# Row scaling, up-weight copies and recurrence halves on ScalarE, weight sums on GpSimd, and another order of all engines' work

**Profiler page.** One profiled execution on the slowest core, in us unless ns is written; L12 is line 12 of the kernel. 1 busy time (PEld: TensorE's weight loads), 2 busy tenths in 40 slices (PEclk: granted clock), 3 DMA queues, 4 the chain that ended last, 5 costly groups with the idle time before them and its releaser, 6 DMA issues.

```text
span 902.7 us, 16953 instructions
## 1 busy us (share of the span) xinstructions
PE 823.8 (91%) x5798; PEld 650.7 (72%) x5798; DVE 621.1 (69%) x1697; ACT 385.1 (43%) x673; POOL 352.8 (39%) x350
## 2 busy tenths in 40 slices
PE   3279998999999899999899999999999999999797
PEld 2179997898889898787556657666566688765464
DVE  6454447772877267635999786776996699888852
ACT  1024434432534245432345545455443476754322
POOL 2670034037402570333762232213268500077663
PEclk9999999999999999999999999999999999999999
DMA  9934121014202321322321212111111232143151
GB/s 311 366 103 123 49 68 46 19 34 120 60 13 63 103 80 27 121 70 73 90 71 36 84 38 60 53 44 36 36 59 42 77 90 84 56 138 100 55 172 56
DMA packets 77290, 75.05 MB, mean 83 GB/s; under 512 B 6836, under 2 KB 60372, under 8 KB 77208
## 3 DMA queue, kind: packets, MB, share of 16 engines
q1 hardware_dynamic: 64808, 58.02, 20.9%
q0 software_dynamic: 6144, 12.60, 4.8%
q10 hardware_dynamic: 6256, 3.36, 1.3%
HBM read 52.72 MB, written 21.23 MB: 82 GB/s over the span
## 4 chain that ended last, share of the span: by engine, by line
PE 61%; DVE 17%; POOL 8%; issue 7%; DMA 4%; ACT 2%; DVEq 0%; SPq 0%; POOLq 0%; ACTq 0%
PE pu L980 6%; PE py L1008 6%; PE py L1070 6%; PE pg L980 5%; POOL yk L1473 4%; POOL sorted_x L1462 4%; PE pexp L1140 2%; PE pmax L1115 2%; PE pg L909 2%; PE pmax L1117 2%; PE pexp L1142 2%; PE pu L909 2%; PE pc L1155 2%; PE pg L911 2%; PE pg L910 2%
## 5 line engine op out<-in xcount | busy, mean ns | idle before, releaser
L1486 POOL TENSOR_TENSOR hid<-hid,wbc 128x512 f32<-128x512 f32 x96 | 123.6, 1291 | 209.1 <-DVE hid L1800 185.4
L1688 DVE TENSOR_TENSOR f_hid<-pu,f_gt 128x512 f32<-128x512 f32 x92 | 63.3, 688 | 88.2 <-PE pu L980 74.4
L1288 ACT ACTIVATE f_gt<-pg 128x512 f32<-128x512 f32 x92 | 54.9, 597 | 145.6 <-PE pg L980 145.5
L980 PE MATMUL pu<-xT,w_room 128*128 128x128 f32 x736 | 100.1, 280 | 3.5 <-DVE f_hid L1688 3.0
L980 PE MATMUL pg<-xT,w_room 128*128 128x128 f32 x736 | 100.3, 280 | 0.7 <-ACT xT L1271 0.7
L1008 PE MATMUL py<-wf,f_hid 128*128 x736 | 97.8, 276 | 2.3 <-DVE yb L1695 2.2
L980 PEld LDWEIGHTS pu<-xT,w_room 128*128 128x128 f32 x736 | 91.6, 195 | 8.0 <-issue 7.3
L980 PEld LDWEIGHTS pg<-xT,w_room 128*128 128x128 f32 x736 | 92.2, 196 | 4.5 <-issue 2.6
L1473 POOL DMA_INDIRECT yk<-sorted_y,slots x64 | 63.2, 987 | 80.3 <-DMA sorted_y<-yb 62.5
L1008 PEld LDWEIGHTS py<-wf,f_hid 128*128 128x128 f32 x736 | 90.1, 192 | 3.9 <-issue 3.2
L1462 POOL DMA_INDIRECT sorted_x<-n_tm,slots x64 | 65.0, 1016 | 56.5 <-DVE slots L1656 38.0
(11 more groups left out here) (319 smaller groups left out, 1739.1 us busy)
## 6 DMA issues: line engine op xcount, KB each, us to landing
wbc<-w_scr SPq DMA_DIRECT2D x96, 256.0 KB, 3.2
xb<-sorted_x SPq DMA_DIRECT2D x31, 256.0 KB, 3.0
wf<-in_wf SPq DMA_DIRECT2D x8, 768.0 KB, 13.6
sorted_y<-yb SPq DMA_DIRECT2D x20, 256.0 KB, 2.4
sorted_x<-mpad ACTq DMA_DIRECT2D x2, 1472.0 KB, 24.7
sorted_s<-yb SPq DMA_DIRECT2D x11, 256.0 KB, 2.3
w_in<-in_wg SPq DMA_DIRECT2D x4, 512.0 KB, 11.1
sorted_x<-mpad SPq DMA_DIRECT2D x1, 1536.0 KB, 8.5
```

The costliest lines, as they stand in the source:

```text
L980: last = nc.tensor.matmul(bank[:, f * P:(f + 1) * P], wcur[:, n % 2, k, f * P:(f + 1) * P], of_block(n), start=True, stop=True)
L1288: nc.scalar.activation(f_gt[:, n % 2, :], pg[0][:, :], ACT.Silu).then_inc(f_silud, 1)
L1486: nc.gpsimd.tensor_tensor(hid[:, n % 4, :], hid[:, n % 4, :], wbc[:, n % 4, :], ALU.mult).then_inc(weighted, 1)
L1688: tt(f_hid[:, n % (FLAG + 1), :], pu[0][:, :], f_gt[:, n % 2, :], ALU.mult).then_inc(f_muld, 1)
```

**Starting point.**

- median of 3 runs: 903.43 us (902.79 to 906.99)
- the profiled execution: 904.54 us, span 902.7 us
- granted TensorE clock, mean: 0.991
- PE (matmul) busy: 823.8 us, 91%
- DVE (VectorE) busy: 621.1 us, 69%
- ACT (ScalarE) busy: 385.1 us, 43%
- POOL (GpSimd) busy: 352.8 us, 39%
- chain that ended last: PE 61%, DVE 17%, POOL 8%, issue 7%, DMA 4%, ACT 2%

**Computes.**

```python
x = x + 0.5 * _L0_ffn_ref(_layernorm(x), ...)   # F1: 8 experts, top 2, hidden 512, silu(x Wg) * (x Wu), then Wd
x = x + _L0_attn_ref(_layernorm(x), ...)        # A: h[t] = keep[t] * h[t-1] + input[t], 192 channels
x = x + 0.5 * _L0_ffn_ref(_layernorm(x), ...)   # F2
x = x + 0.5 * _L1_ffn_ref(_layernorm(x), ...)   # G1: 16 experts, top 4 out of 2 of 4 groups, hidden 128
x = x + _L1_attn_ref(_layernorm(x), ...)        # B: 16 heads of 8, ALiBi bias, causal softmax
x = x + 0.5 * _L1_ffn_ref(_layernorm(x), ...)   # S2 (chunks 0, 1) and G2 (chunks 2, 3)

def _layernorm(x, eps=1e-05):
    return (x - mean(x)) / sqrt(var(x) + eps)
```

**Patch.**

`ln_scale` (the last step of the layer norm), `f_wu` (the copy of an expert's up weights) and `rec_half` go from DVE to ACT. For the scaling as one multiply and one add, `ln_rstd` on GpSimd also computes minus the mean times rstd. `s_w`, the sum of the high and low parts of a sparse block's weights, goes from DVE to GpSimd, and its halved bias column is prepared once in `w_split`. Assumed lengths of many pieces and landings and all `FAVOUR` numbers are replaced, and `place` may now choose among pieces that can start up to `NEAR[e]` later than the first. The work of TensorE is unchanged save for the fillers, whose number follows from the order.

```diff
-              g_turn=.5, att_qk=1.1, att_v=.7, att_max=.6, att_shift=.27, att_exp=.6,
-              att_pv=.8, att_gather=.5, att_turn=.21, att_out=.3,
-              s_logits=1.2, s_count=.8, s_wturn=.5, s_b2=.9, s_xturn=.5, s_gate=.89, s_up=.89, s_down=.89)
-ACT_LEN = dict(ln_hi=.6, ln_copy=.6, f_gap=.25, f_xcopy=.6, f_silu=.6, f_wg=.65, rec_gates=.65, rec_keep=.55, g_exp=.3, route_out=.75,
-               g_silu=.69, g_tanh=1.32, g_sum=.6, att_qk_hi=.6, att_exp_out=.85,
+              g_turn=.5, att_qk=1.1, att_v=.7, att_max=.6, att_shift=0.33, att_exp=.6,
+              att_pv=.8, att_gather=.5, att_turn=0.25, att_out=.3,
+              s_logits=1.2, s_count=.8, s_wturn=.5, s_b2=1.2, s_xturn=.5, s_gate=.89, s_up=.89, s_down=.89)
+ACT_LEN = dict(ln_scale=1.25, ln_hi=.6, ln_copy=.6, f_gap=.25, f_xcopy=.6, f_silu=.6, f_wg=.65, rec_half=.55, f_wu=.65, rec_gates=.65, rec_keep=.55, g_exp=.3, route_out=0.95,
+               g_silu=.69, g_tanh=1.36, g_sum=.6, att_qk_hi=.6, att_exp_out=.85,
                att_pv_out=.38, att_turn_out=.27, s_exp=.3, s_wout=.6, s_xcopy=.6, s_tanh=1.7, s_yout=.6)
-POOL_LEN = dict(ln_rstd=1.35, pool_setup=2.5, vpad_clear=1.2, f_scatter=2.55, f_gather=2.55, g_weigh=1.4, bo_add=1.4, s_scatter=2.55, s_gather=2.55)
-DVE_LEN = dict(setup=1., ln_stats=1.25, ln_scale=1.2, ln_lo=.69, f_lg=.2, f_top=.66, f_index=1.65,
-               f_hot=.6, f_gates=.2, f_base=1.1, f_pos=1.3, f_blocks=.9, f_mul=.69, f_wu=.5, f_yout=.69, f_comb=.78,
-               rec_half=.35, rec_value=.8, rec_input=.75, rec_scan=1.35, rec_add=.7, w_split=2.2, wa_split=2.2, aug_split=2.,
-               g_sigmoid=.5, g_groups=1.2, g_choose=1.2, g_top=1.4, g_places=.5, g_weights=1.6,
+POOL_LEN = dict(ln_rstd=1.9, pool_setup=2.5, vpad_clear=1.2, f_scatter=2.53, f_gather=2.53, g_weigh=1.4, bo_add=1.4, s_scatter=2.53, s_gather=2.53, s_w=3.2)
+DVE_LEN = dict(setup=2.1, ln_stats=1.25, ln_lo=.69, f_lg=.2, f_top=.66, f_index=1.65,
+               f_hot=.6, f_gates=.2, f_base=1.1, f_pos=1.3, f_blocks=.9, f_mul=.69, f_yout=.69, f_comb=0.85,
+               rec_value=.8, rec_input=.75, rec_scan=1.35, rec_add=.7, w_split=2.2, wa_split=2.2, aug_split=5.2,
+               g_sigmoid=0.95, g_groups=1.45, g_choose=1.35, g_top=1.45, g_places=.5, g_weights=1.7,
                g_scale=.75, g_mul=.75, g_add=.69, att_qk_split=.75, att_v_out=.56,
                att_max_out=1.1, att_shift_out=.43, att_norm=.6, att_add=.25,
-               s_sigmoid=.6, s_groups=1.7, s_choose=1.6, s_top=2.5, s_hot=1.3, s_base=1.3, s_pos=2.2, s_blocks=2.1,
-               s_weights=1.8, s_badd=.69, s_w=1.7, s_scale=.95, s_mul=.95, s_comb=.78)
+               s_sigmoid=1.5, s_groups=1.7, s_choose=1.6, s_top=2.5, s_hot=1.3, s_base=1.3, s_pos=2.2, s_blocks=2.1,
+               s_weights=1.8, s_badd=.69, s_scale=1.0, s_mul=1.0, s_comb=1.05)
 SP_LEN = dict(f_load=.1, f_store=.1, g_wbc=.1, g_wTm=.1, wa_in=.1, aug_in=.1, out_store=.1, s_zero=.1, s_load=.1, s_store=.1)
 LENGTHS = dict(PE=PE_LEN, ACT=ACT_LEN, POOL=POOL_LEN, DVE=DVE_LEN, SP=SP_LEN)
 ENGINE_OF = {name: e for e, table in LENGTHS.items() for name in table}
 HOP = .25
-LANDING = dict(s_zero=15., s_scatter=1.3, s_load=2.9, s_store=2.4, s_gather=1.5, f_scatter=1.3, f_load=2.9, f_store=2.4, f_gather=1.5, g_wbc=3.1, g_wTm=2.5, route_out=2.5, wa_in=5., aug_in=4.)
+LANDING = dict(s_zero=15., s_scatter=2.53, s_load=2.9, s_store=2.4, s_gather=2.53, f_scatter=2.53, f_load=2.9, f_store=2.4, f_gather=2.53, g_wbc=3.1, g_wTm=2.5, route_out=0.95, wa_in=5., aug_in=4.)
...
-            [(("w_split", q), [("wg",)]) for q in range(4)]]
+            [(("w_split", q), [("wg",), ("f_up", 3 * q + 2)]) for q in range(4)]]
...
-REST = -80
+REST = -28
 FAVOUR = dict(
-    dense={0: 156, 1: -14, 2: -6, 3: -171, 4: -15, 5: -40},
...
-    f_gates={0: 147, 2: -40, 3: -80},
...
+    dense={0: 139, 1: 2, 2: -40, 3: -140, 4: -167, 5: -20},
...
+    f_gates={1: 15, 2: -33, 3: -16},
...
+NEAR = dict(PE=0.19, ACT=0.28, POOL=0, DVE=0.24, SP=0.18)
...
-            soon = min(at for at, _ in heads)
+            soon = min(at for at, _ in heads) + NEAR[e]
             pick.append(max((h for h in heads if h[0] <= soon), key=lambda h: urgent[h[1][1][h[1][2]][0]] + favour(h[1][1][h[1][2]][0])))
...
+            def ln_scale(stage, c):
+                act.wait_ge(ln_rs, nth("ln_rstd", stage, c))
+                for t in range(c * TI, (c + 1) * TI):
+                    last = nc.scalar.activation(n_tm[:, t, :], x[:, t, :], ACT.Identity, bias=minus[:, t:t + 1], scale=rstd[:, t:t + 1])
+                last.then_inc(ln_nrm, 1)
...
             def f_wg(n):
                 m = f_group_of(n)
                 i = n - f_blocks_of(m)[0]
-                if i == 0:
+                if m not in begins:
                     begins[m] = block_begins(act, mybir.EngineType.Activation, m)
                 if n >= 2:
                     act.wait_ge(f_gmm, n - 1)
                 nc.scalar.activation(wcur[:, n % 2, 0, :], w_all[:, bass.ds(begins[m][i], F0)], ACT.Copy).then_inc(f_wgate, 1)
+            def f_wu(n):
+                m = f_group_of(n)
+                if m not in begins:
+                    begins[m] = block_begins(act, mybir.EngineType.Activation, m)
+                if n >= 2:
+                    act.wait_ge(f_umm, n - 1)
+                v = begins[m][n - f_blocks_of(m)[0]]
+                nc.scalar.activation(wcur[:, n % 2, 1, :], w_all[:, bass.ds(v + F0, F0)], ACT.Copy).then_inc(f_wup, 1)
...
+            def rec_half(c, k):
+                act.wait_ge(rec_sig, nth("rec_gates", c, k + 1))
+                tanh = (r_g, r_both[EH - P:P, :])[k]
+                nc.scalar.activation(tanh, tanh, ACT.Copy, bias=0.5, scale=0.5).then_inc(rec_half_done, 1)
...
                 link(nc.gpsimd.tensor_tensor(r, mv[:, c * TI:(c + 1) * TI, 1], const[:, C_EPS:C_EPS + TI], ALU.add))
-                nc.gpsimd.tensor_tensor(r, r, const[:, C_POW:C_POW + TI], ALU.pow).then_inc(ln_rs, 1)
+                link(nc.gpsimd.tensor_tensor(r, r, const[:, C_POW:C_POW + TI], ALU.pow))
+                m = minus[:, c * TI:(c + 1) * TI]
+                link(nc.gpsimd.tensor_tensor(m, mv[:, c * TI:(c + 1) * TI, 0], r, ALU.mult))
+                nc.gpsimd.tensor_tensor(m, none[:, :], m, ALU.subtract).then_inc(ln_rs, 1)
...
+            def s_w(m):
+                i, g, many = s_group(m)
+                if m == 0:
+                    pool.wait_ge(w_split, 4)
+                if g == 0:
+                    pool.wait_ge(s_tm, i + 1)
+                    pool.wait_ge(s_gated, i + 1)
+                values = group_begins(pool, mybir.EngineType.Pool, m, 0)
+                if m >= 2:
+                    pool.wait_ge(s_umm, m - 1)
+                    pool.wait_ge(s_muld, m - 1)
+                for b, v in enumerate(values):
+                    last = nc.gpsimd.tensor_tensor(scur[:, m % 2, b, :], w_hi_all[:, bass.ds(v, SW)], w_lo_all[:, bass.ds(v, SW)], ALU.add)
+                last.then_inc(s_wd, 1)
...
-                for o in (2 * P, 2 * P + 2):
-                    last = nc.vector.tensor_copy(w_in[:, s, o:o + 2], b13[:, :, s].rearrange("p k e -> p e k"))
-                link(last)
+                nc.vector.tensor_copy(w_in[:, s, 2 * P:2 * P + 2], b13[:, :, s].rearrange("p k e -> p e k"))
+                ts(w_in[:, s, 2 * P + 2], b13[:, 0, s], 0.5, None, ALU.mult)
+                link(ts(w_in[:, s, 2 * P + 3], b13[:, 0, s], 0.0, None, ALU.mult))
...
-            def ln_scale(stage, c):
-                dve.wait_ge(ln_rs, nth("ln_rstd", stage, c))
-                dve.wait_ge(ln_mv, nth("ln_stats", stage, c))
-                for t in range(c * TI, (c + 1) * TI):
-                    last = ts(n_tm[:, t, :], x[:, t, :], mv[:, t, 0:1], rstd[:, t:t + 1], ALU.subtract, ALU.mult)
-                last.then_inc(ln_nrm, 1)
...
-            def f_wu(n):
-                m = f_group_of(n)
-                i = n - f_blocks_of(m)[0]
-                if i == 0:
-                    begins[m] = block_begins(dve, mybir.EngineType.DVE, m)
-                if n >= 2:
-                    dve.wait_ge(f_umm, n - 1)
-                nc.vector.tensor_copy(wcur[:, n % 2, 1, :], w_all[:, bass.ds(begins[m][i] + F0, F0)]).then_inc(f_wup, 1)
...
-            def rec_half(c, k):
-                dve.wait_ge(rec_sig, nth("rec_gates", c, k + 1))
-                ts(value[k], value[k], 0.5, 0.5, ALU.mult, ALU.add).then_inc(rec_half_done, 1)
...
-            def s_w(m):
-                i, g, many = s_group(m)
-                if m == 0:
-                    dve.wait_ge(w_split, 4)
-                if g == 0:
-                    dve.wait_ge(s_tm, i + 1)
-                    dve.wait_ge(s_gated, i + 1)
-                values = group_begins(dve, mybir.EngineType.DVE, m, 0)
-                if m >= 2:
-                    dve.wait_ge(s_umm, m - 1)
-                    dve.wait_ge(s_muld, m - 1)
-                for b, v in enumerate(values):
```

(58 more changed lines are left out.)

**Effect.** Change in run time: -0.46%.

| | before | after |
|---|---|---|
| median | 904.38 us (20 runs, 900.3 to 913.44) | 900.93 us (20 runs, 896.76 to 912.98) |
| ratio of the two | | 0.9954, 95% interval 0.9932 to 0.9975 |
| profiled execution, span | 904.54, 902.7 us | 898.19, 896.4 us |
| PE, DVE busy | 823.8, 621.1 us | 814.9, 549.4 us |
| ACT, POOL busy | 385.1, 352.8 us | 471.6, 390.5 us |

The change gains 0.46%, about 4.2 us, where 10.5 us were forecast; the median of 900.93 us lies in the stated range. One of the 20 runs after, 912.98 us at a granted clock of 0.973, counts as slow and is left out of the ratio. The profiled execution after is one of the quicker ones of its kernel (898.2 against a median of 900.9 us), so the two spans stand 6.3 us apart where the typical executions do only about 4.

What follows compares the result with a forecast made beforehand. TensorE was taken to bound the kernel. About 3 us in S2, 2 us in the norms and 5 to 6 us of idle time and fillers gave 903.4 - 10.5 = 893 us, 8 times in 10 between 879 and 906.

Steps and rivals of the forecast that it cites:

- TensorE bounds the kernel and its real work stays: Whole kernel: TensorE busy 823.8 of 902.7 us, real work untouched; gain only from 79 us idle time and filler matmuls.
- About 90 us off VectorE: VectorE gives up 39.1 us of up-weight copies, 29.7 row scaling, 18.0 weight sums and recurrence halves: about 90 of 621 us.
- Up-weight copies on ScalarE at 623 ns, 57 us in all: ScalarE takes the up-weight copies at about 623 ns each, 57 us; little of the removed work is on the path in F1, F2.
- About 30 us of row scaling on ScalarE: ScalarE, 43% busy, takes some 30 us of row scaling besides the copies and ends near 53% busy.
- Relief of VectorE, 3 us in S2 and 2 us in the norms: Where VectorE gates TensorE: about 3 us regained in S2, 2 us in the norms at start and end.
- The contrary case of the prediction: F silus behind copies or scalings, S2 gate matmuls behind slow sums: 0.1 us per 92 F blocks, 0.2 per 12 S2 groups; 915 us.
- That VectorE gates S2: In S2 VectorE is busy 86.5 of 105 us while TensorE misses 6.3 us; about 3 us regained there.
- GpSimd's sums are hidden by two buffers: GpSimd takes 47 weight sums, about 30 us, 2.6 us for a group of four, which two buffers should hide.
- 5 to 6 us from order and fillers: Outside S2 and the norms: 5 to 6 us of idle time and fillers, from shorter VectorE queue and order laid with other lengths.

**Why the prediction had the sign right and the size wrong.**

The forecast was 10.5 us of gain, from 903.4 to 893; the measured gain is 0.46% (0.25 to 0.68), about 4.2 us. That lies just inside the class "within 0.5%", which had a chance of 0.17, and the interval reaches beyond it. The main cause, in one sentence: the moves cost 11 us in the order that was there, and the new order, laid for them, had to win that back before anything was gained. With all pieces moved but the old order kept, the kernel took 915.6 us, 11 us more than before. With the new order but no piece moved it took 926.5 us, 22 us more. Both together take 900.9. So neither half gains by itself; whether an order laid afresh with all pieces at their old homes would have gained the same was not tried, nor were the new lengths, the `FAVOUR` numbers and `NEAR` tried apart.

- **TensorE bounds the kernel and its real work stays: right.** Fillers fell from 304 to 226, and PE busy from 823.8 to 814.9 us.
- **About 90 us off VectorE: right as a sum, less as busy time.** The durations of its operations add to 95 us less, but its busy time fell by 72 us, from 621.1 to 549.4, since operations overlap in the trace.
- **Up-weight copies on ScalarE at 623 ns, 57 us in all: right.** Their worth on the path was small as said. With them alone put back on VectorE in the new order the kernel took 902.7 us, which the interval does not tell from 900.9.
- **About 30 us of row scaling on ScalarE: too low.** It took 39.4 us, 482 ns each against 378 on VectorE. The Trainium skill, ScalarE: Activation LUTs, section "What ACT_TABLE_LOAD costs", gives 186 ns plus 0.833 ns an element, and 93 ns more for each per-partition operand; the estimate by it for 128 elements with scale and bias is 479 ns, and the trace's median of 480 ns agrees.
- **Relief of VectorE, 3 us in S2 and 2 us in the norms: this step failed.** It counted a shorter VectorE queue as a gain of its own, whatever the order, and put the longer way of the norm at nothing. In the old order with all pieces moved except the scaling VectorE was 47 us emptier and the time was 904.4 us, a ratio of 0.999: nothing. Moving the scaling as well cost 1.3%, about 12 us. The norms did not get shorter but longer: GpSimd's part grew from 1.31 to 1.88 us, since it also makes minus the mean times rstd, and the four scalings of a chunk from 1.11 to 1.65. The contrary case of the prediction had named a scaling in front of an awaited activation, and that was seen: ScalarE's way from a weight copy to the next expert's activation grew from 3.5 to 4.9 us. But it was priced at 0.1 us a block in F, not at 0.3 to 2.0 us at six of the norms, and a stretch of half clock behind a wait, some 3 us in the profiled execution, was not priced.
- **That VectorE gates S2 was seen only in the new order.** With the new order and every piece on VectorE, a stretch of S2 that takes 50 us in the kernel after took 59, with VectorE busy 51.6 us of it. With the weight sums alone put back the kernel took 904.8 us, 4.0 us more than after, and with the scaling alone put back 905.0, 5.8 us more by the ratios.
- **GpSimd's sums are hidden by two buffers: the price was near, the hiding held only in part.** They took 33.1 us against about 30. In the kernel after they wait for a free buffer (24.8 us of idle time before them), and no wait of TensorE for them stands in the trace. But in the old order they stood in one list with the 32 scatters that S2 waits for, which then took 54.0 instead of 50.3 us; a lead of 4.8 us over the kernel before shrank to 1.4 there. The new order brings the scatters to 39.3 us with the sums on the same engine.
- **5 to 6 us from order and fillers: mis-sized.** It had no row behind it. Between the kernel with all pieces moved in the old order and the change lies 1.7%, 15 us. Of these 11 only pay back what the moves cost.
- **Given back at the end.** In the profiled executions the change led by 9.8 us when the last chunk's norm was done, and by 7.2 when its routing weights were sent out. Two small VectorE steps of that routing chain took 1.9 us each instead of some 0.2. VectorE in the kernel after (start us, us, what):

```profile
831.18 1.91 DVE L1763 TENSOR_SCALAR lg<-lg 128x64 f32<-128x64 f32 x1
833.13 0.55 DVE L1764 RECIPROCAL sc<-lg 128x64 f32<-128x64 f32 x1
...
834.63 0.22 DVE L1775 TENSOR_TENSOR gcmp<-gmax 128x64 f32<-128x64 f32 x1
834.88 1.93 DVE L1776 TENSOR_TENSOR gcmq<-gmax 128x64 f32<-128x64 f32 x1
836.85 0.23 DVE L1777 TENSOR_TENSOR gcmq<-gcmq,const 128x64 f32<-128x64 f32 x1
```

and GpSimd in the same time:

```profile
830.79 0.94 POOL L1538 DMA_INDIRECT yk<-sorted_s,sslot  x1 [0.30 <-issue]
831.76 1.27 POOL L1515 TENSOR_TENSOR hid<-hid,wbc 128x512 f32<-128x512 f32 x1
833.19 0.99 POOL L1538 DMA_INDIRECT yk<-sorted_s,sslot  x1 [0.16 <-issue]
834.48 0.95 POOL L1538 DMA_INDIRECT yk<-sorted_s,sslot  x1 [0.30 <-issue]
835.45 1.27 POOL L1515 TENSOR_TENSOR hid<-hid,wbc 128x512 f32<-128x512 f32 x1
```

Both long steps end with GpSimd's product: 833.09 beside 833.03, 836.81 beside 836.72. The reciprocal beside a DMA issue alone took its usual time. Beside a product of 1.08 us that both chains have, the same chain before had one long step, a cast of 1.45 us instead of some 0.3. The 2 us or so that differ come near to the 2.6 us of lead lost between the norm and the weights, but no run of its own tested that they moved the end.

The clock took a little as well. The median granted clock over the runs was 0.992 before and 0.9885 after, as an estimate (0.992 - 0.9885) x 900 = 3 us. Whether the missing fillers are the reason is open, since no run changed them alone.

Left open too is why the moves back to VectorE cost so much more together (26 us) than singly (11 us). Some 9 us of it, estimated as (0.9885 - 0.979) x 925, go with the lower clock of that kernel, 0.979.

**What to carry to other kernels.**

When every engine keeps strictly to a list, moving a piece and re-laying the list are one change: time the move in the old order and the new order without the move, or the gain of neither is known. Where the order was laid for the move, an order laid for the old home is the fairer rival. A busy share of 80% on a side engine is no price for its work; ask which awaited piece will stand behind the moved one in its new list, and count each such meeting (here 0.3 to 2.0 us at six of the norms), with what has to be computed for the new engine's form of the piece. A slow piece on GpSimd is cheap for its consumer with two buffers and still dear for the DMA issues in the same list.

**What the runs showed of the hardware.**

A VectorE operation on SBUF can last through several GpSimd operations, not one. In the kernel after, an x update of 128x128 that usually takes 0.35 us took 4.47, on VectorE:

```profile
782.43 0.36 DVE L2000 SCALAR_TENSOR_TENSOR x<-yk,sgate,x 128x128 f32<-128x128 f32 x1 [0.67 <-DMA yk<-sorted_s,sslot]
782.82 4.47 DVE L2001 SCALAR_TENSOR_TENSOR x<-yk,sgate,x 128x128 f32<-128x128 f32 x1
```

beside three products in a row on GpSimd:

```profile
783.43 3.70 POOL L1515 TENSOR_TENSOR hid<-hid,wbc 128x512 f32<-128x512 f32 x3
```

It ended 0.16 us after the third, and had begun 0.6 us before the first, beside a DMA issue of GpSimd. The Trainium skill, SBUF — State Buffer, section "Who interferes with whom", says that a VectorE instruction with two SBUF inputs contends with a GpSimd instruction that reads SBUF. The trace agrees in kind, and here the operation lasted through three of them. VectorE's operations with an input from PSUM kept their 0.75 us beside GpSimd's products. The change did not reduce such waits: what VectorE's operations took beyond the usual time of their shape, taken as the median of the same line and shape and counted where it was over 0.25 us, sums to 25.2 us before and 25.7 after.

The granted clock differs between orders of the same matmuls: medians of 0.992 before, 0.9885 after, and 0.979 with the new order and all pieces on VectorE, over 31, 20 and 6 runs. With all pieces moved in the old order it fell to 0.5, that is 1.2 GHz, for 6.8 us after TensorE had been busy 2.18 of 3.70 us, and a pair of 128x512 matmuls took 2.08 us there against 1.13 at full clock.
